# Unsplit adjacency blocks moved from the end of the stream into it

## The edit

The three loads of unsplit blocks are issued before pieces 35, 38 and 39 instead of behind all pieces. The eight blocks are multiplied one each in front of the heads of pieces 37 to 44, instead of four before and four after the turns of the high half. The two turns stand last, and each closes its chunk.

```diff
--- before.py
+++ after.py
@@ -64,6 +64,12 @@
 
 
 DIRECTS = [(2, DIRECT_FROM, 4), (3, DIRECT_FROM, 2), (3, DIRECT_FROM + 2, 2)]
+
+
+
+DIRECT_BEFORE = {35: 0, 38: 1, 39: 2}
+
+DIRECT_AT = {37: [(0, 0)], 38: [(0, 1)], 39: [(0, 2)], 40: [(0, 3)], 41: [(1, 0)], 42: [(1, 1)], 43: [(2, 0)], 44: [(2, 1)]}
 
 
 def x_columns(i):
@@ -253,8 +259,15 @@
 
         @block.sync
         def _(sp):
+            def load_direct(n):
+                blocks = DIRECTS[n][2]
+                source = adj[DIRECT_ENDS[n] - P * P * blocks:DIRECT_ENDS[n]].rearrange("(p w) -> p w", p=P)
+                sp.dma_start(direct[n][:, :], source).then_inc(direct_landed[n], 16)
+
             for load in LOADS:
                 what, n = load
+                if what == "adj" and n in DIRECT_BEFORE:
+                    load_direct(DIRECT_BEFORE[n])
                 if load in RAW_NEEDS and RAW_NEEDS[load]:
 
                     sp.wait_ge(rest_ready, RAW_NEEDS[load])
@@ -268,9 +281,9 @@
                 if load == ("adj", H_BEFORE - 1):
                     sp.dma_start(residual[:, :], h).then_inc(h_landed, 16)
             sp.dma_start(h_t[:, :], h_turned).then_inc(h_t_landed, 16)
-            for n, (_, _, blocks) in enumerate(DIRECTS):
-                source = adj[DIRECT_ENDS[n] - P * P * blocks:DIRECT_ENDS[n]].rearrange("(p w) -> p w", p=P)
-                sp.dma_start(direct[n][:, :], source).then_inc(direct_landed[n], 16)
+            for n in range(len(DIRECTS)):
+                if n not in DIRECT_BEFORE.values():
+                    load_direct(n)
             for u in range(2):
                 g, low, high = UNITS[u]
 
@@ -574,17 +587,13 @@
                 return nc.tensor.matmul(rows_of(g, c), source[:, c * P:(c + 1) * P], identity[:, :],
                                         start=False, stop=closes, is_transpose=True)
 
-            def multiply_direct(n):
-                c, first, blocks = DIRECTS[n]
+            def multiply_direct(n, j, closes=False):
+                c, first, _ = DIRECTS[n]
+                at = first + j - DIRECT_FROM
 
                 pe.wait_ge(direct_landed[n], 16)
-                for j in range(blocks):
-                    at = first + j - DIRECT_FROM
-                    last = nc.tensor.matmul(rows_of(1, c), direct[n][:, j * P:(j + 1) * P],
-                                            last_x[:, at * F:(at + 1) * F], start=False,
-                                            stop=(n == len(DIRECTS) - 1 and j == blocks - 1))
-                return last
-
+                return nc.tensor.matmul(rows_of(1, c), direct[n][:, j * P:(j + 1) * P],
+                                        last_x[:, at * F:(at + 1) * F], start=False, stop=closes)
 
             pe.wait_ge(identity_ready, 1)
             for i in range(len(PIECES)):
@@ -601,21 +610,22 @@
                         last = turn(1, c, last_t, c == PART - 1)
                     last.then_inc(rows_ready[1], 1)
 
+                if i == min(DIRECT_AT):
+
+                    pe.wait_ge(landed["late", len(LATE_SIZES) - 1], 16)
+                for n, j in DIRECT_AT.get(i, []):
+                    multiply_direct(n, j)
                 multiply_heads(i)
                 if i > 0:
                     multiply_rests(i - 1)
                 if i == LAY_AT:
                     lay_residual()
 
-            pe.wait_ge(landed["late", len(LATE_SIZES) - 1], 16)
             multiply_rests(len(PIECES) - 1)
-            multiply_direct(0)
 
             pe.wait_ge(last_t_ready, 2)
             turn(1, PART, last_t, True).then_inc(chunk_ready[0], 1)
-            turn(1, PART + 1, last_t, False)
-            multiply_direct(1)
-            multiply_direct(2).then_inc(chunk_ready[1], 1)
+            turn(1, PART + 1, last_t, True).then_inc(chunk_ready[1], 1)
 
 
 def kernel(x, adj, L0_gnn_h):
```

## The program it belongs to

```python
def _layernorm(x, axis=-1, eps=1e-05):
    m = jnp.mean(x, axis=axis, keepdims=True)
    v = jnp.var(x, axis=axis, keepdims=True)
    return (x - m) / jnp.sqrt(v + eps)

def _L0_gnn_ref(x, adj, h):
    return (1.0 - 0.1) * (adj @ x) + 0.1 * h

x = _layernorm(x + _L0_gnn_ref(x, adj, L0_gnn_h), axis=-1)
```

## Baseline

| | |
|---|---|
| time, median of 2 runs | 132.06 us (131.37 to 132.75) |
| time of the profiled execution | 131.2 us |
| its span on the slowest core (core 6) | 129.0 us; all cores 126.6 to 129.0 us |
| TensorE matmul busy | 102.2 us (79%) |
| VectorE busy | 88.4 us (68%) |
| ScalarE busy | 76.3 us (59%) |
| DMA | 38.88 MB, mean 301 GB/s |
| chain that ended last | DMA 55%, PE 26%, ACT 9%, DVE 3% |

### Profiler output for the unedited kernel

The page is one execution under the profiler, slowest core; times in us unless marked ns, Lnnn a source line. Parts: engine busy times, 40 slices in busy tenths (PEclk is TensorE's granted clock), DMA queues, the critical chain, the costliest instruction groups (busy, mean ns, idle before and its releaser), DMA issues.

```text
span 129.0 us, 1381 instructions; the slowest of 8 cores (126.6 to 129.0 us)
## 1 busy us (share of the span) xinstructions
PE 102.2 (79%) x488; PEld 82.1 (64%) x488; DVE 88.4 (68%) x84; ACT 76.3 (59%) x70; POOL 10.3 (8%) x26
## 2 busy tenths in 40 slices
PE   0019579669393999999859959999999899999960
PEld 0017346457170786787547837888886689999950
DVE  0035486468070999996957849869586779889862
ACT  4132755390606978667357666496666586687741
POOL 3000000000000000000000000000000002853800
PEclk9999999968977999999995999999999999999999
DMA  2999999999999999999999999999999999996121
GB/s 72 182 328 358 356 308 351 345 317 360 320 351 337 323 362 329 334 352 342 326 353 354 320 372 324 324 320 326 336 331 314 321 352 336 311 313 211 43 99 41
DMA packets 9366, 38.88 MB, mean 301 GB/s; under 512 B 1040, under 2 KB 1936, under 8 KB 7184
## 3 DMA queue, kind: packets, MB, share of 16 engines
q1 hardware_dynamic: 9360, 38.80, 90.7%
HBM read 38.27 MB, written 0.52 MB: 301 GB/s over the span
## 4 chain that ended last, share of the span: by engine, by line
DMA 55%; PE 26%; ACT 9%; DVE 3%; SPq 3%; issue 1%; DVEq 0%; ACTq 0%
DMA raw<-adj 55%; PE tail L532 14%; PE acc L532 10%; ACT head L378 9%; SPq L267 3%; DVE rest L476 2%; PE rows L583 1%; PE rows_first L574 0%; ACT normed L389 0%; DVE centered L495 0%; DVE stats L424 0%; PE rows_low L574 0%; PE rows L574 0%; DVE mean_var L429 0%; DVE rstd L458 0%
## 5 line engine op out<-in xcount | busy, mean ns | idle before, releaser
L476 DVE TENSOR_TENSOR rest<-raw,head 128x1024 fp32r<-128x1024 f32 (+4 forms) x51 | 77.3, 1546 | 29.7 <-ACT head L378 24.2
L378 ACT CAST head<-raw 128x1024 fp32r<-128x1024 f32 (+4 forms) x51 | 66.1, 1310 | 41.4 <-DMA raw<-adj 25.8
L532 PE MATMUL acc<-head 128*128 128x512 f32 x56 | 17.3, 433 | 10.2 <-ACT head L378 10.2
L532 PEld LDWEIGHTS acc<-head 128*128 128x128 f32 x56 | 10.8, 205 | 15.3 <-ACT head L378 13.3
L532 PE MATMUL acc<-rest,head 128*128 128x512 f32 x56 | 19.1, 424 | 0.0
L532 PE MATMUL acc<-head,rest 128*128 128x512 f32 x56 | 18.5, 412 | 0.2 <-DVE rest L476 0.2
L532 PE MATMUL acc<-head,own_head 128*128 128x512 f32 x16 | 6.3, 481 | 11.7 <-ACT head L378 11.7
L532 PE MATMUL tail<-head,late_head 128*128 128x256 f32 x52 | 13.9, 295 | 0.4 <-ACT head L378 0.3
L532 PE MATMUL tail<-head,late_rest 128*128 128x256 f32 x52 | 13.2, 283 | 0.0
L532 PEld LDWEIGHTS acc<-head,rest 128*128 128x128 f32 x56 | 11.0, 198 | 3.2 <-DVE rest L476 0.6
L532 PEld LDWEIGHTS acc<-rest,head 128*128 128x128 f32 x56 | 11.4, 203 | 2.6
(11 more groups left out here) (65 smaller groups left out, 66.1 us busy)
## 6 DMA issues: line engine op xcount, KB each, us to landing
raw<-adj SPq DMA_DIRECT2D x14, 1152.0 KB, 17.5
raw<-adj SPq DMA_DIRECT2D x25, 512.0 KB, 19.4
raw<-adj SPq DMA_DIRECT2D x3, 1024.0 KB, 12.9
raw<-adj SPq DMA_DIRECT2D x7, 256.0 KB, 15.8
raw<-x_late SPq DMA_DIRECT2D x3, 512.0 KB, 16.7
own<-x_own SPq DMA_DIRECT2D x2, 256.0 KB, 7.8
residual<-h SPq DMA_DIRECT2D x1, 384.0 KB, 22.2
last_x<-x_late SPq DMA_DIRECT2D x1, 256.0 KB, 17.0
```

Of the source, the lines that this page charges most:

```text
L378: nc.scalar.copy(head_of(load), raw_of(load)).then_inc(head_ready, 1)
L476: nc.vector.tensor_tensor(rest_of(load), raw_of(load), head_of(load).bitcast(fp32), ALU.subtract).then_inc(rest_ready, 1)
L532: last = nc.tensor.matmul(bank, x_part(i, first + j), ring[:, at + cols.start:at + cols.stop], start=opens, stop=closes and ends)
```

## A guess before measuring

Near the end neither TensorE time nor DMA bandwidth was taken to be spare. The last piece 1.80 us later, plus a 1.66 us ending, minus 2.04 us, gave 1.4 us; 0.2 us for stalls led to 133.6 us, range 132.0 to 135.0 us.

## Timing with the edit

The kernel now needs 1.6% more time.

| | before | after |
|---|---|---|
| time, median | 131.18 us (10 runs) | 133.35 us (11 runs) |
| ratio | | 1.0162, 95% interval 1.0129 to 1.0195 |
| the profiled execution's time | 131.2 us | 133.61 us |
| its span on the slowest core | 129.0 us (core 6) | 131.4 us (core 4) |

The change made the kernel 2.2 us slower, 1.6%. A second measurement, in another set of runs, gave 133.63 against 130.84 us: 2.1%, interval 1.7 to 2.5%. Ratios and intervals use undisturbed runs only, while a median can include a run in which one die was slowed.

The account below looks back on a forecast made before the run.

Parts of the forecast that it names:

- the one that the forecast put first: Stream ahead of the last pieces: the direct blocks moved there make the last piece end about 1.80 us later.
- The loads add a little: Loads ahead of the high half: 512 KB take about 1.6 us against 1.1 us of blocks; 0.2 us added for stalls.
- the 0.18 us that the forecast read at piece 41: Second high piece, cast starting at 113.42 us: TensorE waited 0.18 us for that cast, so it already came late.
- 1.80 us of blocks in a stream without holes: TensorE stream before the last pieces: no holes, so the moved blocks delay the last piece's end by about 1.80 us.
- the 1.4 us forecast: Blocks' move and ending together, before load stalls: 1.80 + 1.66 - 2.04 = 1.4 us later.
- The bare ending: Last piece's end to chunk 3's statistics: 0.63 + 0.31 + 0.72 us, 1.66 us in all, against 2.04 us before.
- The other side: Slowest cores' stream: more holes take the blocks for nothing, and the shorter ending saves 0.4 us, giving 131.7 us.

## Looking back

### Why the prediction was right, and which of its terms was mis-sized

**Direction and size of the whole: right.** Forecast were 133.6 us from 132.06 us, 1.2% slower; measured were 133.35 us from 131.18 us, 1.6% slower, and 2.1% in a second set of runs. That the two times after the change lie only 0.25 us apart is partly luck: the forecast started from the median of two runs, and the same kernel took 0.9 us less over ten. The main cause is not the one that the forecast put first. It is the order of the loads: 512 KB moved ahead of pieces (the numbered loads of the adjacency) that TensorE was waiting for or all but waiting for. With the loads moved alone and the blocks left at the end, the kernel took 134.95 us against 133.43 us, 1.1% or 1.5 us. The second cause is the moved TensorE work: with resident data in place of the loads, so that only the order of the multiplications and turns differed, the new order took 133.81 us against 133.14 us for the old one, 0.7 us, and 0.9 us by the two ratios to the kernel before; the spread of the runs leaves this second figure uncertain. Together 1.6 to 1.8%, about the two measurements of the whole.

**"The loads add a little", 0.2 us for stalls: wrong, 1.5 us.** The forecast knew that bandwidth was full (326 GB/s) and that the 512 KB take 1.6 us, but it set 1.1 us of blocks against them, and it looked at one piece, the second of the high half (41). The first 256 KB stand ahead of piece 35, and the first block comes only in front of piece 37. After the change TensorE waited 0.47 to 1.50 us for piece 35's cast on every core, with no block at hand to fill it. The delay then grew. Counted from the landing of piece 34, means over the cores, piece 35 landed after 2.4 to 2.7 us in the four kernels with early loads and after 1.5 to 1.9 us in the four without; piece 41 after 13.0 to 13.4 us and after 10.9 to 11.5 us.

There was little slack to swallow this. In the profiled execution before, TensorE began piece 35 0.07 us after its cast had ended, and pieces 36 to 41 0.3 to 0.8 us after theirs (means over the cores); only from piece 42 on were casts more than 1 us ahead. No matmul behind piece 35 waited there, and the 0.18 us that the forecast read at piece 41 was a wait of the weight load; but a delay of 1 to 2 us was more than the slack. Holes in the stretch of the second group's pieces rose from 0.56 to 1.74 us per core, and to 2.82 us with the loads moved alone. Beside piece 35's, the waits of TensorE after the change are easy to overlook in the profile: the next largest, for piece 39's cast, is 0.2 to 0.4 us on five cores.

The page "DMA: Bandwidth & Descriptors" of the Trainium skill says, under "Queues, rings and completion order", that each DMA engine consumes its descriptors in ring order. The trace agrees: piece 35, issued behind the first moved load, kept its cast on core 4 waiting 1.50 us where it had waited not at all. The same page of the Trainium skill, under "Specifications", gives about 358 GB/s as one core's share of HBM. The traces of the slowest cores show 316 to 333 GB/s at a DMA share of 0.99 to 1.03 between 100 and 115 us, before and after.

**1.80 us of blocks in a stream without holes: the work was sized rightly (1.78 us), the "without holes" nearly.** With resident data about 0.43 us of it fell into waits, so the move, with the shorter ending, cost 0.7 to 0.9 us and not the 1.4 us forecast. The overstated term (by 0.5 to 0.7 us) and the understated one (by 1.3 us) partly cancelled; that the total came out better than its parts is luck.

**The bare ending, 1.66 us instead of 2.04: right (1.58 us).** Taking the blocks away from behind the last piece gives back only 0.48 us of their 1.8, since last_t, the turn and chunk 2's statistics ran under them. With the eight multiplications left out of the kernel before, it gained 0.6 us. So the blocks stood where they were cheap: 0.6 us there. With the loads already early, having the blocks in the stream cost 1.5 us over leaving them out (133.63 against 132.10 us; 1.3 us by the ratios).

**The other side, 131.7 us because blocks fill holes for nothing:** the holes exist, 0.4 to 2.6 us per core in two profiled executions with the change, but the early loads themselves tore most of them. The blocks did fill some: with the loads early, holes are 2.6 us per core without blocks and 1.4 us with them. The time, which is the slowest core's, still rose by 1.5 us; how that price spreads over cores and runs stays open.

### What to carry to other kernels

Work that fills the wait at the end of a kernel is cheap there: price it by what leaves the end when it goes (0.6 us), not by its busy time (1.8 us), before moving it into a stream whose engine is full. When a queue is full, as it was here, a load moved forward delays the loads behind it, and the place to look is the first consumer behind the first moved load, not the last; compare the delay with how long each piece lies ready before it is used. What is meant to fill the delay must come before that consumer. A forecast can come out right with two terms wrong, so measure the terms apart.

### What the runs showed that was not expected

- One unsplit fp32 block with 128 moving columns takes two matmul records, 0.22 us in the stream; one fp32r matmul with 256 columns takes 0.12 us. Per column that is 3.7 times as much (0.22/128 against 0.12/256).
- The same kernel before took 131.18, 133.43 and 130.84 us in three sets of runs, two of them known to be of different chips: the sets lie 2.0% apart, as much as the change is worth, so only ratios within one set count here.
